# Weight casts and loads moved between the stages of a fused attention, MLP and expert kernel

## The edit

The 16 narrowings of attention come every eighth step (6, 14, ..., 126) instead of every fifth (3 to 78); the zero fills move from step 8i + 6 to 8i + 2. In attention's last steps the kernel now loads the MLP's first six fc1 pieces (steps 113 to 118, on SyncE's queue, one a step, instead of all on ScalarE's at 113), its first four tiles, and three fc2 pieces (step 128); it normalizes and transposes two tiles (steps 117 to 122) and folds four fc1 pieces (123 to 129). The small loads for this (layer norm 2, fc1's bias) stand in the setup. The arena is laid out so that these buffers lie over finished ones. At the MLP's end the experts' weights are loaded on SyncE's queue, two experts right behind the last matmuls and six when the last two tiles' outputs have been issued, ahead of the barrier; the gathered tiles are loaded on ScalarE's queue instead of SyncE's.

```diff
+    off_a = A.off
+    A.off = A.base
+    wfc1_bf = A.alloc("wfc1_bf", [128, 8 * DFF], BF16)
+    wfc2_bf = A.alloc("wfc2_bf", [128, 32 * D], BF16)
+    x1r = [A.alloc(f"x1r{i}", [128, D], F32) for i in range(4)]
+    zb = A.alloc("zb", [128, D], BF16)
+    zT = [A.alloc(f"zT{i}", [128, 8 * 256], BF16) for i in range(2)]
+    off_z = A.off
...
+    def load_x1(t, *toks):
+        T_m1[t] = move("sync", x1r[t % 4][:, :], s_x1[t, :, :],
+                       msem[f"x{t % 4}"], T_s2st.get(t - 4), T_u.get(t - 4),
+                       *toks)
...
+    def fold(q, b=1, tok=None):
+
+        for m in range(4 * q, 4 * q + 4):
+            tk = mms(bf(b)[:, 64 + m:65 + m],
+                     [(wf1[:, 8 * q + k, ts(m % 4, 128)], lnb2_bf[:, k:k + 1])
+                      for k in range(8)], T_f1[q], T_lnb2, T_b1s.get(q - 1), tok)
+        T_b1s[q] = run("vector", lambda e: e.tensor_tensor(
+            fc1b_fm[:, 4 * q:4 * q + 4], bf(b)[:, 64 + 4 * q:68 + 4 * q],
+            fc1b_fm[:, 4 * q:4 * q + 4], ALU.add), tk, T_fb)
+        for k in range(8):
+            T_w1s[q] = run("vector", lambda e, k=k: e.tensor_scalar(
+                wf1[:, 8 * q + k, :], wf1[:, 8 * q + k, :],
+                lnfm2[:, k:k + 1], None, ALU.mult), tk, T_ln2)
+
+    def prep_parts(t, *toks):
+
+        x, st, g = x1r[t % 4], stz[t % 4], t // 2
+        tk = {}
+
+        def p1():
+            tk["s"] = ln_stats(x, st, T_m1[t])
+            tk["r"] = ln_rstd(st, st[:, 14:15], tk["s"])
+
...
+        def p2():
+            T_zb[t] = run("vector", lambda en: en.tensor_scalar(
+                zb[:, :], x[:, :], st[:, 12:13], st[:, 14:15],
+                ALU.subtract, ALU.mult), tk["r"], tk["s"], T_zt.get(t - 1),
+                *toks)
...
+    def z_unit(t):
+        i = fcnt[0] % 2
+        fcnt[0] += 1
+        T_zt[t] = transposes(bb(FB[i]), zb, 8, T_zb[t], fdone[i])
+
+        def evac():
+            fdone[i] = T_zTe[t] = run("vector", lambda e: e.tensor_copy(
+                zT3[0][:, :, ts(t % 2, 128)], v3(bb(FB[i]), 8)), T_zt[t])
+        return evac
+
+    def fold_unit(q):
+        i = fcnt[0] % 2
+        fcnt[0] += 1
+        fold(q, FB[i], fdone[i])
+        fdone[i] = T_b1s[q]
+        return lambda: None
+
+    T_f1, T_f2 = {}, {}
+    A.off = off_a
+
+    zp = []
+    tail = {117: lambda: zp[0][0](), 118: lambda: zp[0][1](), 119: lambda: z_unit(0),
+            120: lambda: zp[1][0](), 121: lambda: zp[1][1](), 122: lambda: z_unit(1)}
+    for q in range(4):
+        tail[123 + 2 * q] = lambda q=q: fold_unit(q)
...
-        if p % 5 == 3 and p // 5 < 16:
-            narrow(p // 5, dsem[f"c{p // 5}"])
-        if p == 113:
-
-            assert not queue
-            for q in range(6):
-                T_f1[q] = move("scalar", wqkv_bf[:, ts(q, 4096)], s_w[2 * q],
-                               dsem[f"f1{q}"], T_cast[2 * q], T_qkvdone)
-        if p % 8 == 6 and p // 8 < 8:
+        if p % 8 == 6 and p // 8 < 16:
+            narrow(p // 8, dsem[f"c{p // 8}"])
+        if 113 <= p < 119:
+
+            assert not queue and not lnq
+            q = p - 113
+            T_f1[q] = move("sync", wqkv_bf[:, ts(q, 4096)], s_w[2 * q],
+                           dsem[f"f1{q}"], T_cast[2 * q], T_qkvdone)
+        if p == 114:
+            for t in range(4):
+                load_x1(t, T_qkvdone, T_a[15], T_a[16], T_a[17], T_hst[15],
+                        T_hst[16], T_tr[16], T_tr[17])
+            zp = [prep_parts(t, T_tr[16], T_tr[17]) for t in range(2)]
+        if p in tail:
+            ev = tail[p]()
+            if ev is not None:
+                evs.append(ev)
+        if p == 128:
+            for q in range(3):
+                T_f2[q] = move("sync", kT[:, ts(q, 4096)], s_w[2 * q + 1],
+                               msem[f"f2{q}"], T_cast[2 * q + 1], T_S[NP - 1])
+        if p % 8 == 2 and p // 8 < 8:
             fill(p // 8)
...
+    for q in range(8):
+        if q not in T_f2:
+            T_f2[q] = move("sync", wfc2_bf[:, ts(q, 4096)], s_w[2 * q + 1],
+                           msem[f"f2{q}"], T_cast[2 * q + 1])
+        if q == 3:
+            T_row = [move("sync", rs(i), wide(j), msem[f"r{i}"])
+                     for i, j in ((0, 2), (1, 1), (2, 0))]
+            T_tri = move("sync", tri[:, :], tri_in[:, :], msem["tr"])
+            T_ti = move("sync", tid[:, :], tid_in[:, :], msem["ti"])
+            T_bc = move("sync", base_c[:, :], base_in[:, :], msem["bc"])
+        if q in (3, 4):
+            T_f1[q + 3] = move("sync", wfc1_bf[:, ts(q + 3, 4096)],
+                               s_w[2 * q + 6], msem[f"f1{q + 3}"],
+                               T_cast[2 * q + 6])
...
-    load_x1(0)
-    load_x1(1)
-    T_ln2 = move("sync", lnfm2[:, :], ln2_fm[:, :], msem["ln"])
-    T_fb = move("sync", fc1b_fm[:, :], fc1b_fm_in[:, :], msem["fb"])
-    for t in (2, 3):
-        load_x1(t)
-    T_row = [move("sync", rs(i), wide(j), msem[f"r{i}"])
-             for i, j in ((0, 2), (1, 1), (2, 0))]
...
-    T_f2 = {}
-    for q in range(8):
-        if q not in T_f1:
-            T_f1[q] = move("scalar", wfc1_bf[:, ts(q, 4096)], s_w[2 * q],
-                           msem[f"f1{q}"], T_cast[2 * q])
-        T_f2[q] = move("scalar", wfc2_bf[:, ts(q, 4096)], s_w[2 * q + 1],
-                       msem[f"f2{q}"], T_cast[2 * q + 1])
...
-    for t in range(2):
-        for f in prep_parts(t):
-            f()
     for mu in range(256 + 2):
-        if mu == 0:
-            fold(0)
-        if mu % 4 == 1 and mu // 4 < 7:
+        if mu % 4 == 1 and mu // 4 < 7 and mu // 4 + 1 not in T_w1s:
...
+    def load_expert(i):
+        T_e1[i] = move("sync", wfc1_bf[:, ts(i, 4096)], s_w[16 + 2 * i],
+                       esem[f"w1{i}"], T_cast[16 + 2 * i], T_mu1[255])
+        T_e2[i] = move("sync", wfc2_bf[:, ts(i, 4096)], s_w[17 + 2 * i],
+                       esem[f"w2{i}"], T_cast[17 + 2 * i], T_2o[NT_OWN - 1])
+
+    load_expert(0)
+    load_expert(1)
+    for i, f in enumerate(chores):
+        if i == 10:
+            for e_ in range(2, NEXP):
+                load_expert(e_)
         f()
 
     for n in ["sh0", "sh1"] + [f"s{i}" for i in range(4)]:
-        need("sync", (msem[n], msem[n].n))
+        need("gpsimd", (msem[n], msem[n].n))
     for n in [f"g{i}" for i in range(4)]:
         need("gpsimd", (msem[n], msem[n].n))
     barrier()
...
-    A.off = off_r
...
-    T_e1, T_e2 = {}, {}
-    for e_ in range(NEXP):
-        T_e1[e_] = move("scalar", w1_bf[:, ts(e_, 4096)], s_w[16 + 2 * e_],
-                        esem[f"w1{e_}"], T_cast[16 + 2 * e_])
-        T_e2[e_] = move("scalar", w2_bf[:, ts(e_, 4096)], s_w[17 + 2 * e_],
-                        esem[f"w2{e_}"], T_cast[17 + 2 * e_])
...
-        T_xsl[n] = move("sync", xsu[n % 8][:, :], s_xs[ITEMS[i][0]][r0:r0 + 128, :],
+        T_xsl[n] = move("scalar", xsu[n % 8][:, :], s_xs[ITEMS[i][0]][r0:r0 + 128, :],
...
-    T_b1 = move("sync", b1fm[:, :], b1_fm_in[:, :], esem["b1"])
-    T_gb = move("sync", rs(0), wide(3), esem["gb"])
+    T_b1 = move("gpsimd", b1fm[:, :], b1_fm_in[:, :], esem["b1"])
+    T_gb = move("gpsimd", rs(0), wide(3), esem["gb"])
```

More of the change, by code:

```diff
@@ L157, in build_program @@
     nhalf = sb("nhalf", [128, 1], F32)
+    lnfm2 = sb("lnfm2", [128, 16], F32)
+    lnb2_bf = sb("lnb2_bf", [128, 8], BF16)
+    fc1b_fm = sb("fc1b_fm", [128, 32], F32)
+    stz = [sb(f"stz{i}", [128, 16], F32) for i in range(4)]
     cbc = sb("cbc", [128, 8 * 128], BF16)
@@ L347, in build_program @@
     dsem = {n: _alloc_sem(f"d_{n}") for n in (
-        *[f"c{i}" for i in range(16)], *[f"f1{i}" for i in range(6)],
+        "ln2", "fb", *[f"c{i}" for i in range(16)], *[f"f1{i}" for i in range(6)],
         "c", "ln1", "qkb", "id", "cen", "wm0", "wm1", "wm2", "wm3", "wK", "wV", "wQ",
@@ L369, in build_program @@
     T_cen = move("sync", cent[:, :], cent_in[:, :], dsem["cen"])
+    T_ln2 = move("sync", lnfm2[:, :], ln2_fm[:, :], dsem["ln2"])
+    T_fb = move("sync", fc1b_fm[:, :], fc1b_fm_in[:, :], dsem["fb"])
+    T_lnb2 = run("vector", lambda e: e.tensor_copy(lnb2_bf[:, :], lnfm2[:, 8:16]),
+                 T_ln2)
     T_wm = [move("gpsimd", wm3[:, 2 * i:2 * i + 2, :],
@@ L777, in fill @@
                      dsem["z"], T_zero[-1])
+    off_a = A.off
[6 more added lines that the diff above has]
+    off_z = A.off
+    lg_all = A.alloc("lg_all", [128, NT_OWN * 8], F32)
+    mk_all = A.alloc("mk_all", [128, NT_OWN * 16], F32)
@@ new lines, in build_program @@
+    vm_all = A.alloc("vm_all", [128, NT_OWN * 8], F32)
+    idx_all = A.alloc("idx_all", [128, NT_OWN * 2], U32)
+    macc = [A.alloc(f"macc{i}", [128, 8], BF16) for i in range(2)]
+    base_c = A.alloc("base_c", [128, 16], F32)
+    onesq = A.alloc("onesq", [128, 128], BF16)
+    off_r = A.off
+    xres = [A.alloc(f"xres{i}", [128, D], F32) for i in range(2)]
+    tT = [A.alloc(f"tT{i}", [128, 256], BF16) for i in range(4)]
+    h2u = [A.alloc(f"h2u{i}", [128, ROWW], U32) for i in range(2)]
```

(88 more changed lines are left out.)

## What the kernel has to compute

```python
mod = (silu(c) @ wmod).reshape(4, 6, 1, 1024)            # sa, ca, ga, sb, cb, gb
ga, gb = sign(g) * max(|g|, 0.25)
h = layernorm(x) * (1 + ca) + sa                         # x: 4 x 4096 x 1024
# attention: 16 heads, windows of 128 queries, keys of the window and its two neighbours
q, k, v = layernorm(h, ln1) @ qkv_w.T + qkv_b
h = h + softmax(q k^T / 8) v @ proj_w.T + proj_b
h = h + gelu(layernorm(h, ln2) @ fc1_w.T + fc1_b) @ fc2_w.T + fc2_b   # 1024 -> 4096 -> 1024
x = x + ga * h
h = layernorm(x) * (1 + cb) + sb
logits = cos(h, centroids) + h @ w_route.T               # top 2 of 8, softmax of the two
y = sum_e gate_e * (gelu(h @ w1[e] + b1[e]) @ w2[e] + b2[e])          # 1024 -> 512 -> 1024
return x + gb * y
```

## The kernel as it stood

| | |
|---|---|
| median of 3 runs (lowest to highest) | 1597.11 us (1594.04 to 1607.72) |
| the profiled execution | 1602.11 us, its slowest core's span 1600.6 us |
| busy, share of that span: TensorE, VectorE, ScalarE, GpSimd | 75%, 43%, 31%, 16% |
| DMA queue of GpSimd (q0): bytes, share of the 16 DMA engines' span | 86.16 MB, 35.9% |

### Profiler output for the unedited kernel

How to read it: one execution, slowest core, us unless ns; L and a number is a source line. 1 busy time by engine, 2 the same in 40 slices (tenths; PEclk the granted TensorE clock), 3 DMA queues, 4 the chain that set the end, 5 groups by cost and what they waited for, 6 DMA issues and landing times.

```text
span 1600.6 us, 24962 instructions; the slowest of 8 cores (1562.1 to 1600.6 us)
## 1 busy us (share of the span) xinstructions
PE 1206.5 (75%) x8877; PEld 697.8 (44%) x8877; DVE 687.9 (43%) x1355; ACT 489.6 (31%) x1106; POOL 262.0 (16%) x362
## 2 busy tenths in 40 slices
PE   3119998576584888772999998999999713999996
PEld 1104444233342454340666666666666501333453
DVE  0176477354552566551433534525345340333332
ACT  0003555333342464430222232222223201233332
POOL 2022111010010100000101211212112120243333
PEclk8558999888787998675899999999999955999998
DMA  9943399999976633536915657657233139989864
GB/s 164 166 108 119 60 145 186 178 116 177 147 148 84 114 85 80 152 99 206 251 38 135 176 93 172 151 87 180 61 116 120 54 118 320 254 175 171 155 131 81
DMA packets 104560, 223.12 MB, mean 139 GB/s; under 512 B 14352, under 2 KB 47264, under 8 KB 100336
## 3 DMA queue, kind: packets, MB, share of 16 engines
q0 software_dynamic: 56064, 86.16, 35.9%
q1 hardware_dynamic: 31184, 87.56, 17.9%
q10 hardware_dynamic: 17184, 47.73, 12.2%
HBM read 192.64 MB, written 117.10 MB: 194 GB/s over the span
## 4 chain that ended last, share of the span: by engine, by line
PE 52%; DMA 18%; DVE 10%; issue 6%; ACT 4%; another core or an unknown queue 3%; POOL 3%; ACTq 3%; POOLq 0%; DVEq 0%; SPq 0%
PE bank L238 21%; PE pair L238 15%; PE bank L1016 10%; DMA y<-arena 6%; DMA arena<-wmod 5%; DMA arena<-wqkvT 3%; PE bank L246 3%; ACTq L231 3%; DMA arena<-s_x 2%; ACT arena L586 2%; DVE arena L582 2%; PE pair L246 1%; PE pair L558 1%; DVE arena L254 1%
## 5 line engine op out<-in xcount | busy, mean ns | idle before, releaser
L238 PE MATMUL bank<-arena 128*128 128x512 bf16 (+6 forms) x1712 | 387.0, 369 | 71.0 <-ACT arena L506 31.9
L238 PE MATMUL pair<-arena 128*128 128x256 bf16 (+3 forms) x2880 | 361.9, 271 | 14.6 <-DMA arena<-wqkvT 10.5
L238 PEld LDWEIGHTS pair<-arena 128*128 128x128 bf16 x2880 | 252.7, 99 | 117.4 <-issue 26.3
L1016 PE MATMUL bank<-arena 128*128 128x512 bf16 x1024 | 267.3, 381 | 3.1 <-DVE arena L1035 3.1
L238 PEld LDWEIGHTS bank<-arena 128*128 128x128 bf16 (+2 forms) x1712 | 145.9, 102 | 254.0 <-issue 143.5
L1006 ACT ACTIVATE arena<-pair,arena 128x256 bf16<-128x256 f32 x256 | 121.4, 474 | 351.7 <-PE pair L238 350.1
L586 ACT ACTIVATE arena<-pair,arena 128x384 bf16<-128x384 f32 x256 | 146.5, 578 | 166.8 <-DVE arena L582 150.1
L246 PE MATMUL bank<-ident_bf,arena 128*128 128x128 bf16 x1040 | 94.2, 238 | 75.9 <-DVE arena L460 36.2
L1358 DVE SCALAR_TENSOR_TENSOR arena<-bank,arena,repl 128x512 f32<-128x512 f32 (+1 forms) x96 | 71.9, 749 | 157.6 <-PE bank L238 157.6
L1016 PEld LDWEIGHTS bank<-arena 128*128 128x128 bf16 x1024 | 100.7, 98 | 75.0 <-issue 10.3
L260 POOL TENSOR_SCALAR arena<-arena 128x1 f32<-128x1 f32 x68 | 40.8, 600 | 549.2 <-DVE arena L256 549.2
(11 more groups left out here) (131 smaller groups left out, 1024.0 us busy)
## 6 DMA issues: line engine op xcount, KB each, us to landing
arena<-s_w ACTq DMA_DIRECT2D x32, 1024.0 KB, 24.2
arena<-x_ext SPq DMA_DIRECT2D x34, 512.0 KB, 6.2
s_w<-w_in POOLq DMA_DIRECT2D x16, 1024.0 KB, 13.1
s_xsa<-arena ACTq DMA_DIRECT2D x4, 2084.0 KB, 48.0
arena<-s_xsa SPq DMA_DIRECT2D x32, 260.5 KB, 15.5
s_h<-arena SPq DMA_DIRECT2D x16, 512.0 KB, 4.5
arena<-wmod POOLq DMA_DIRECT2D x16, 512.0 KB, 9.2
arena<-s_h SPq DMA_DIRECT2D x16, 512.0 KB, 8.0
```

The lines of the kernel that those rows point to most:

```text
L238: fn = (lambda e, l=l, r=r, i=i: e.matmul(out, l, r, start=(i == 0), stop=(i == n - 1)))
L1016: T_2[mu] = run("tensor", lambda e, lt=lt, n=n, b=b: e.matmul(bf(b)[:, :], tT[mu % 4][:, ts(lt, 128)], wf2[:, m, ts(n, 512)], start=(m == ...
```

## On the chip

Run time went down by 5.0%.

The changed kernel takes 1518.58 us (median of 10 runs, 1514.1 to 1524.04) against 1596.26 us (10 runs of the kernel before, 1590.84 to 1607.72): a ratio of 0.9503, 95% interval 0.9479 to 0.9528, or 77.7 us less. The forecast was 1490 us, 107 us less, in a range of 1450 to 1545. All times here are of executions in the chip's faster state; in some executions the cores of one die are granted a lower clock, and the kernel takes some per cent longer. In the profiled executions the slowest core's span went from 1600.6 to 1514.5 us.

What follows compares the result with a forecast made beforehand. TensorE was taken to set the pace, standing still in three places. Gains of 70 + 17 + 20 = 107 us from 1597 gave 1490 us, range 1450 to 1545 in 8 cases of 10.

Steps and rivals of the forecast that it cites:

- The stops in attention: Attention: of 105.8 us that TensorE waits for wmod slices, about 70 us go with narrowings spread over 126 steps.
- The handover to the MLP: After attention's last store: MLP work starts 27 us earlier, attention's last steps grow 10 us; net 17 us.
- The handover to the experts: After the MLP's matmuls: with weights already under way, expert matmuls start about 1330 us, 20 us earlier.
- The rival that would have made it slower: Attention: narrowings, loads, folds crowd the last 16 steps, zero fills keep early stops; about 1640 us; slower by over 1% 0.03.

## Looking back

### Why the prediction was right in sign and range, and 29 us too hopeful

The forecast was 107 us of gain in three terms; the kernel gained 77.7 us (1596.26 to 1518.58, ratio 0.9503). The main cause of the gain is the new schedule of the narrowings, the float32-to-bf16 casts of later weights in HBM, one every eight attention steps instead of every five: alone in the kernel before it took 1595.4 to 1559.52 us, and taken back alone from the changed kernel it cost 44 us (1562.32). Whether the rate did it or the fixed place between the modulation units, which came with it, isn't separated.

- **The stops in attention: right in mechanism, too large in size.** The prediction counted on about 70 of 105.8 us of long waits for wmod slices. (The first of the three, 27.63 us, is named "another core or an unknown queue" in the chain; it is one of them, as on that core, the slowest of the kernel before, the wmod load issued at 272.30 us took 57.2 us to land, until 329.5, where that wait ends.) On the mean of the cores these waits fell from 102.2 to 55.6 us, by 46.6; attention's loop fell by 48.5 us, and by 46.7 us between the changed kernel with the old schedule (530.8) and without (484.1). The term was mis-sized because one step in it failed: that each wmod load has at most one narrowing ahead of it was true, but not enough, and the zero fills on ScalarE's queue were left out of the sum. On core 4 of the changed kernel two stops of 34.59 and 39.81 us remain, with a 2 MB fill under way each; the first came although the narrowing ahead of that load landed 3 us after the load's issue. With the fills moved to steps 50 to 106 a wmod load took 6.6 us to land (median) beside the narrowing alone and 23.6 us beside narrowing and fills; the stops moved with the fills and the kernel took 1533.6 us. The Trainium skill, page "DMA: Bandwidth & Descriptors", section "Issuing engines are not separate DMA queues", says that transfers started by different engines run on the same 16 DMA engines and interleave. These landings agree: with fills on another queue a 512 KB load landed 17 us later.

- **The handover to the MLP: right.** Forecast were 27 us of handover less about 10 us of longer attention steps. The way from the last score matmul to fc2 fell by 26.3 us (54.0 to 27.7); the two tiles and four folds in attention's last steps cost 5.9 us there (484.1 against 478.2 with them put back) and save 11.8 us behind the barrier. The rest of the handover, 14.5 us, remains without them; the early loads are what is left of the change there, and the small load of ln_fm in front of the first tile had held 15.42 us of the chain on the slowest core (11.8 to 16.2 on the eight). How it divides among these loads wasn't tried.

- **The handover to the experts: wrong.** Forecast were 20 us, with the expert weights already under way and only the token tiles behind the barrier. Measured were 0.3 us (80.1 to 79.8 from fc2's last weight load to the experts' first Gelu). The step that failed was the price of putting weights ahead of the barrier, in its words "the scatters being somewhat slower", with nothing for the tiles: on core 4 the DMA engines were 96% busy at 304 GB/s from the last fc2 matmul to the barrier's end, the last scatter took 10.94 us to land (4.43 on the slowest core before), and the tiles behind the barrier 22.32 us. With the weights of six experts held back until four tiles had landed, the way was 58.5 us, 21.3 less: on the mean of the cores the last scatter landed 7.2 us and the tiles 13.3 us sooner. So the expected gain is there; but the experts' stage became 18.1 us longer (226.4 to 244.5), with waits for scatter-adds of up to 30.67 us, and the kernel took 1519.4 us. Paced, 2 MB with each of the first six items, it took 1518.86 us, with 57.5 and 243.0 us. The two stretches together were 306.4 us before, 306.2 after, 303.0 held back and 300.5 paced. So the gain was lost to contention in one order and mostly given back later in the others: in the middle of the experts' stage GpSimd's queue, with the scatter-adds, uses 62.7% of the DMA engines and the tiles 16.5%, and with weights in the rest the scatter-adds took 10.3 us to land instead of 7.9 (medians), while GpSimd waited 80.4 us of 150 for them instead of 7.6. What little was left didn't reach the metric: over all executions the mean of the cores' spans was 1507.3 us after the change, 1501.7 with the weights held back and 1503.5 paced, and the slowest core's 1516.3, 1516.2 and 1517.0.

- **The rival that would have made it slower came in part.** One half of it was that the early stops stay because the zero fills made them: 55.6 of the 102.2 us did stay, and moved when the fills were moved. The other half didn't come. It was that loads, folds and narrowings crowd attention's last 16 steps and bring wmod stops of 40 us there. A wmod load issued at 628.74 us did take 28.4 us to land on core 4, but TensorE's chain shows no stop on it; the unit that needs it stands eight steps behind the one before.

What stays open: whether any order of weights, tiles and scatter-adds beats the three tried; whether the scatter-adds' rule of waiting item by item, and not the engines' time, is what costs the gain there; and why the cores' spans lie closer together after the change (25 us apart by the median instead of 41).

### What to carry to other kernels

When a load in the background stops an engine that runs in order, count all streams that the DMA engines carry in that stretch, on every queue, and not only the queue of the load: spreading one of two streams (16 casts up to step 126 instead of 78) gave 36 to 44 us, and moving the other only moved the stops. Before moving weights out of a handover, look at the DMA share of the stage that would take them: at 0.80, with transfers on which buffers wait, the 21 us won ahead of it came back as 18 us inside it. Small loads that head a stage belong in the setup; here one held the chain for 15 us.

### What the runs showed of the hardware that was not expected

- The scatter-adds of 512 KB into y are dear in DMA time: in 150 us, 29 of them and what else GpSimd's queue carried (15.34 MB) took 62.7% of 16 engines, 0.627 x 150 = 94 us of all engines, or 163 GB/s, while tiles and weights together moved 310 GB/s in the stretch ahead of it. They landed in 7.9 us (median, 9.6 at most) with the weights in place and in 10.3 us (21.2 at most) with 8.39 MB of weights among them, when 2 MB were loaded with each of the first six items.
- With the fills moved to steps 50 to 106, a cast from float32 to bf16 in HBM, 1 MB written, landed in 13.3 us (median of 3) ahead of the fills and in 45.0 us beside fills of 2 MB, which themselves took 35.1 us.
- The Trainium skill, page "HBM Reference", section "Specifications (TRN2)", gives about 358 GB/s as a core's share with both cores of a pair streaming. In the handover to the experts, with all eight cores at work, where the DMA engines were 94 to 96% busy, mostly with plain loads, core 4 moved 304 to 310 GB/s, below that share (in the kernel before the slowest core moved 327 from 740 to 760 us, at a share of 0.98); with casts and fills in attention the engines were as full at 161 to 171 GB/s, so bytes alone don't tell how full they are.
